# Layer norm, relative-position attention and a four-bit feed-forward in one kernel: other slots for the projection jobs, four relative steps with every group of value products, the input's quantisation a unit ahead

## The chip, the cores and the metric

One core of a Trainium2 chip. The metric is the device time of the kernel in microseconds, lower is better. The times below are of three runs and of one execution that was profiled.

## The reference, cut to what matters

```
x: (4, 512, 128)                        xn = layernorm(x)
q, k, v = xn @ W.T + b                  16 heads of 8 columns
idx  = clip(col - row, -64, 64) + 64    rk = embK[idx]; rv = embV[idx]
logits = q k^T + einsum(q, rk)
w    = softmax(logits)
s    = (w v + einsum(w, rv)) @ Wo.T + bo
fp4_linear(x, w): both sides divided by max|.|/6 of each block of 16,
                  rounded to 0 .5 1 1.5 2 3 4 6, multiplied back, then x @ w.T
g    = silu(fp4_linear(silu(fp4_linear(xn, w_gate)) * fp4_linear(xn, w_up), w_down))
out  = x + s * g
```

## The kernel before

The 2048 rows are cut into 16 units of 128 rows (4 batches of 4 units); each unit has 16 heads, so there are 256 heads, written `n`. All five engines run an order that is written out by hand: after a prologue comes one loop over slots `n`, and in slot `n` each engine does its step for head `n` less a fixed lag and whatever jobs have their offset there. `due(n, offset)` gives the unit for which slot `n` is the given offset from the unit's first head. So an offset of 22 means slot 6 of the following unit; texts below count slots 0 to 15 within a unit, offsets modulo 16. The lag for the exp is 2, for PE's transpose of the probabilities 4, for ACT's copy of it 5.

In every slot PE computes the scores of head `n` (`p_s`, two banks), and transposes the probabilities of head `n`-4 into `p_t` (two banks); DVE (`partial_rows`) adds the relative window `win` and takes the row minimum, `lrow`, `mins` (L919); ACT does the exp (L694) and the copy of a transposed head into the ring `pT` (L702). Every fourth slot (2, 6, 10, 14) has the products with the values for four heads, `pv`, into `p_pv` (L1190). Once a unit, 16 relative steps (`rel_values`, L1213, into `p_rv`) multiply the probabilities with the table of relative values. DVE transposes `p_rv` into `relT`; GpSimd (POOL) masks and adds it and makes `att`.

The relative score terms go per group of four heads: PE `p_r`, ACT copies to `d_rows` (L710), GpSimd two instructions (`steps`, L559, and `d_rows`, L562), a DMA writes them skewed to DRAM and another loads them as `win`. Window columns at the ends of the sequence are cleared by a GpSimd memset (`zero_edge`, L571) for groups of the first and last unit of a batch.

All other PE results, the jobs, share a single bank `p_m`. PE writes job i only when the reader of job i-1 has released the bank (`job_free`, semaphore `m_free`), and the jobs have one order, made by `plan_jobs` from the tables `UNIT_JOBS` and `BATCH_JOBS`. A job's reader, on ACT or DVE, has its place a slot later. The jobs of a unit: xq (transpose of the quantised input; read by ACT, `xqT`), gate and up (two projections; gate read by ACT's tanh and then DVE, up by DVE into `f_g`), ht (three transposes of the quantised hidden rows; ACT, `hqT`), down (ACT's tanh, DVE `ffn_gate`), pvt (four transposes of `pv_sb`; DVE `rinv`, `pv_q`), at (transpose of `att`; ACT `attT`), wo (DVE `y_end`). For a later batch there are xn, q, v and k.

The quantisation of a tile, kind 0 the input (128 columns) and kind 1 the hidden rows (352), is a chain between DVE and GpSimd: DVE maximum, scale, reciprocal; GpSimd `quant_t` (L538); DVE exponent (L945) and `m` (L950); DVE round (L955); GpSimd `finish_quant` (L547, L549).

```
LAG_EXP, LAG_T, LAG_EV, LAG_PV = 2, 4, 5, 10
UNIT_JOBS = {"xq": 7, "gate": 8, "up": 10, "ht": 22, "down": 33, "pvt": 28, "at": 43, "wo": 47}
BATCH_JOBS = {"xn": 3, "q": 5, "v": 18, "k": 20}
RELV_SLOTS = (22,) * 6 + (26,) * 6 + (30,) * 4
```

Of the kernel before, what the change touches and what calls it, by code (L numbers as in the profile page):

```python
# [112 lines left out]
def build(nc, x, Wq, bq, Wk, bk, Wv, bv, Wo, bo, embK, embV, w_gate, w_up, w_down, out):  # L113
# [4 lines left out]
    with ExitStack() as ctx:  # L118
# [54 lines left out]
        xqT = sb("xqT", [P, P])  # L173
        f_e = sb("f_e", [P, F])
# [80 lines left out]
        v_const = sem("vector_constants")  # L255
        v_ln = sem("layernorm_steps")
# [45 lines left out]
        quant = [(xq[:, :], xqT[:, :], xq[:, :], P), (t_a[:, :], t_b[:, :], hq[:, :], F)]  # L302
# [26 lines left out]
        def _(sp):  # L329
# [119 lines left out]
            for n in range(SLOTS):  # L449
# [19 lines left out]
                v = due(n, 42)  # L469
# [172 lines left out]
        def _(act):  # L642
# [89 lines left out]
            for n in range(SLOTS):  # L732
# [32 lines left out]
                b = due_batch(n, BATCH_JOBS["q"] + 1 + 5)  # L765
# [23 lines left out]
                if n == 18:  # L789
# [5 lines left out]
        def _(dve):  # L795
            dve.memset(p_pv[:, :], 0.0).then_inc(v_const, 1)
            dve.memset(eps[:, :], LN_EPS).then_inc(v_const, 1)
            dve.memset(win_zero[:, BRING * GRP * WIN:], 0.0).then_inc(v_zero, 1)
# [184 lines left out]
            for n in range(SLOTS):  # L983
# [3 lines left out]
                u = due(n, 2)  # L987
                if u is not None:
                    quant_scale(0, u)
                u = due(n, 4)  # L990
                if u is not None:
                    quant_exponent(0, u)
                u = due(n, 5)
                if u is not None:
                    quant_round(0, u)
                u = due(n, 15)
                if u is not None:
                    quant_scale(1, u)
# [319 lines left out]
```

## Time and profile before

| | us |
|---|---|
| median of three runs | 512.88 |
| lowest and highest of them | 508.24, 516.21 |
| the profiled execution | 514.48 |
| its span, first to last instruction | 512.8 |
| mean granted TensorE clock in it | 0.983 |

The span is what the profile shows; the time of the same execution is 1.7 us longer. The profile names the engines PE (TensorE matmul), PEld (its weight loads), DVE (VectorE), ACT (ScalarE), POOL (GpSimd) and SP (which issues the DMAs). A matmul in float32 is two instructions in the trace.

### The profile page before, as it was taken

Reading aid. Unit: us, or ns where it says so; the run is one execution under the profiler, and the core shown is the slowest. Engines: PE = TensorE matmul, PEld = TensorE weight load, DVE = VectorE, ACT = ScalarE, POOL = GpSimd, SP = SyncE. Lnnn points to the kernel's source line nnn. Section 1 sums busy time; section 2 is a strip of 40 time slices with the busy share of each in tenths; the row PEclk is TensorE's granted clock in tenths of the full one; section 3 lists DMA queues with packets and bytes.
Section 4 is the critical chain, followed back from the end, with each engine's and each line's share of the span. In section 5 each row is a group of like instructions: output and inputs, shape, how many; then the busy total and the mean of one; then the engine's idle time right before and its main releaser. Section 6 shows DMA issues by size and latency. Waiting matters only on the chain.

```text
span 512.8 us, 16710 instructions
## 1 busy us (share of the span) xinstructions
PE 398.9 (78%) x6431; PEld 314.6 (61%) x6431; DVE 335.5 (65%) x935; ACT 370.0 (72%) x733; POOL 316.3 (62%) x400
## 2 busy tenths in 40 slices
PE   3314887898788887898988886888789898988883
PEld 1103665776667665676757674777667676867662
DVE  6797486584738476584858377675748585848541
ACT  2213796988768976888888886788788888878660
POOL 5464456475674846675766838584857666675444
PEclk9999899999999999999999999999999999999997
DMA  6686553556643454367644353557644443434200
GB/s 177 136 152 160 135 177 102 159 163 153 149 136 88 121 146 123 96 194 184 148 119 121 92 158 104 152 168 165 157 110 111 127 132 119 137 100 117 75 13 17
DMA packets 93196, 66.53 MB, mean 130 GB/s; under 512 B 4988, under 2 KB 92862, under 8 KB 93118
## 3 DMA queue, kind: packets, MB, share of 16 engines
q1 hardware_dynamic: 93118, 65.47, 47.7%
q8 instruction: 52, 0.85, 0.8%
q14 instruction: 26, 0.21, 0.2%
HBM read 42.25 MB, written 23.21 MB: 128 GB/s over the span
## 4 chain that ended last, share of the span: by engine, by line
PE 31%; ACT 26%; issue 17%; DVE 10%; POOL 8%; DMA 5%; SPq 1%; DVEq 0%; ACTq 0%; POOLq 0%
ACT lrow L694 11%; ACT pT L702 8%; PE p_pv L1190 8%; PE p_t L1088 6%; PE p_rv L1213 4%; DVE lrow L919 3%; PE p_m L1088 3%; PE p_s L1162 3%; PE p_m L1252 2%; DMA k_st<-d_parts 2%; PE p_m L1126 2%; POOL d_rows L562 2%; POOL steps L559 1%; PE p_m L1265 1%; ACT f_e L746 1%
## 5 line engine op out<-in xcount | busy, mean ns | idle before, releaser
L919 DVE CUSTOM_DVE_ANT_1 lrow<-p_s,win 128x512 f32<-128x512 f32 x240 | 162.8, 679 | 124.4 <-PE p_s L1162 118.0
L694 ACT ACTIVATE lrow<-lrow,mins 128x512 f32<-128x512 f32 x256 | 187.9, 734 | 3.4 <-DVE mins L919 3.2
L1088 PE MATMUL p_t<-ident,lrow 128*128 128x128 f32 x1024 | 159.3, 278 | 37.8 <-ACT pT L702 36.0
L702 ACT ACTIVATE pT<-p_t 128x512 f32<-128x512 f32 x256 | 155.0, 606 | 4.6 <-PE p_t L1088 4.6
L1088 PEld LDWEIGHTS p_t<-ident,lrow 128*128 128x128 f32 x1024 | 117.8, 142 | 65.2 <-ACT lrow L694 34.5
L1162 PE MATMUL p_s<-k_st,q_st 96*128 96x128 bf16 (+1 forms) x640 | 100.3, 255 | 9.9 <-DVE mins L919 5.2
L562 POOL TENSOR_TENSOR d_rows<-d_rows,steps 128x512 f32<-128x512 f32 x64 | 82.1, 1282 | 5.0
L538 POOL TENSOR_TENSOR f_g<-f_g,qrecip 128x352 f32<-128x352 f32 x16 | 12.6, 786 | 109.5 <-DVE qrecip L938 109.5
L559 POOL TENSOR_TENSOR steps<-band,d_rows 128x512 f32<-128x512 f32 x64 | 68.0, 1062 | 11.9 <-ACT d_rows L710 11.4
L1190 PE MATMUL p_pv<-pT,vv 128*9 128x128 f32 x2048 | 69.1, 276 | 0.7 <-ACT pT L702 0.7
L1162 PEld LDWEIGHTS p_s<-k_st,q_st 96*128 96x128 bf16 x640 | 49.7, 98 | 24.2 <-issue 7.7
L1190 PEld LDWEIGHTS p_pv<-pT,vv 128*9 128x9 f32 x2048 | 49.9, 91 | 12.1 <-issue 10.8
L710 ACT ACTIVATE d_rows<-p_r 128x512 f32<-128x512 f32 x64 | 39.0, 610 | 16.3 <-DMA d_skew<-d_rows 9.9
L1149 PE MATMUL p_r<-rel_k,q_st 96*128 96x128 bf16 x256 | 36.3, 227 | 17.2 <-ACT d_rows L710 11.3
L1149 PEld LDWEIGHTS p_r<-rel_k,q_st 96*128 96x128 bf16 x256 | 26.4, 105 | 26.1 <-ACT d_rows L710 12.0
L778 ACT ACTIVATE attT<-p_m 128x128 f32<-128x128 f32 x16 | 4.4, 277 | 38.2 <-PE p_m L1088 38.2
L919 DVE CUSTOM_DVE_ANT_0 lrow<-p_s,win 128x512 f32<-128x512 f32 x16 | 11.1, 692 | 27.7 <-PE p_s L1162 27.7
L1252 PE MATMUL p_m<-gate_up_w,xqT 128*128 128x352 f32 x64 | 26.3, 494 | 0.0
L1213 PE MATMUL p_rv<-pT,rel_vl 128*32 128x64 f32 x768 | 24.6, 222 | 0.0
L1213 PE MATMUL p_rv<-pT,rel_vr 128*32 128x64 f32 x768 | 24.6, 222 | 0.0
L547 POOL TENSOR_TENSOR f_g<-f_g,t_b 128x352 f32<-128x352 f32 x16 | 14.9, 932 | 13.4 <-DVE f_g L955 13.4
L750 ACT ACTIVATE hqT<-p_m 128x256 f32<-128x256 f32 x16 | 6.1, 384 | 21.8 <-PE p_m L1088 21.8
(144 smaller groups left out, 614.5 us busy)
## 6 DMA issues: line engine op xcount, KB each, us to landing
d_skew<-d_rows SPq DMA_DIRECT2D x64, 256.0 KB, 3.3
win<-d_skew SPq DMA_DIRECT2D x32, 512.0 KB, 4.0
win<-d_skew SPq DMA_DIRECT2D x32, 384.0 KB, 3.5
d_parts<-qk_parts SPq DMA_DIRECT2D x12, 224.0 KB, 4.1
k_st<-d_parts SPq DMA_DIRECT2D x8, 336.0 KB
k_st<-d_parts SPq DMA_DIRECT2D x8, 224.0 KB
d_parts<-qk_parts SPq DMA_DIRECT2D x12, 128.0 KB, 3.6
q_st<-d_parts SPq DMA_DIRECT2D x16, 96.0 KB
```

Of the source, the lines that this page charges most:

```text
L559: pool.tensor_tensor(steps[:, :, :], band[:, :].unsqueeze(1).to_broadcast([P, GRP, P]), rows[:, :, 0:1].to_broadcast([P, GRP, P]), ALU.mul ...
L562: pool.tensor_tensor(rows, rows, steps[:, :, :], ALU.add).then_inc(g_d, 1)
L694: act.activation(lrow[:, n % LRING, :], lrow[:, n % LRING, :], ACT.Exp, bias=mins[:, n % 8:n % 8 + 1], scale=-1.0).then_inc(a_p, 1)
L702: act.activation(pT[:, n % PRING, :, :].rearrange("p a b -> p (a b)"), p_t[n % 2][:, :], ACT.Copy)\
L710: act.activation(d_rows[:, g % DRING, :, :].rearrange("p a b -> p (a b)"), p_r[:, :], ACT.Copy)\
L919: dve.tensor_tensor_reduce(halves[0], halves[1], rel, -1.0, BIG, ALU.add, ALU.min, mins[:, n % 8:n % 8 + 1]).then_inc(v_l, 1)
L1088: return pe.transpose(dst, src, ident[0:rows, 0:rows])
L1149: last = pe.matmul(p_r[:, j * P:(j + 1) * P], stack(g * GRP + j), rel_k[:, :], start=True, stop=True)
L1162: last = pe.matmul(p_s[n % 2][:, i * P:end * P], stack(n), k_st[:, b % 2, h // 2, source[i]:source[i] + (end - i) * P], start=True, stop=True)
L1190: last = pe.matmul(p_pv[32 * j:32 * j + DK + 1, gh * P:(gh + 1) * P], vv[:, b % 2, kind, h, :], pT[:, (g * GRP + j) % PRING, t, :], start= ...
L1213: last = pe.matmul(dst, tab[:, t0:t0 + 4 * DK], pT[:, s0:s0 + NH, tile, q0:q0 + 4], start=(side == 0), stop=(side == 1))
L1252: pe.matmul(p_m[:, 0:F], xqT[:, :], gate_up_w[:, k, :], start=True, stop=True).then_inc(m_full, 1)
```

## The change

The tables get other offsets. In slots of a unit: xq 7 to 4, gate stays in 8, up 10 to 12, ht 6 to 5, down 1 to 9 (of the next unit both, so 8 slots earlier in time), pvt 12 to 1 (5 slots later), at 11 to 13, wo 15 to 0; q from 5 to 6, k from 4 to 6. The 16 relative steps, so far six, six and four in slots 6, 10 and 14, go four each into slots 6, 10, 14 and 2, the slots of the value products. The chain that quantises the input runs for the next unit, `due_x`, with its own tile `x_m` for the exponents (before it borrowed `xqT`). Two DVE steps, exponent and `m`, become `scalar_tensor_tensor` instructions, one with the same tile as both inputs, one with a broadcast column `round_col`. DVE's steps stand in another order within a slot; ACT's copy `pv_sb` stands behind the exp and copy of its slot. The rest are places of readers, DMAs and GpSimd steps that follow the tables.

```
-UNIT_JOBS = {"xq": 7, "gate": 8, "up": 10, "ht": 22, "down": 33, "pvt": 28, "at": 43, "wo": 47}
+UNIT_JOBS = {"xq": 4, "gate": 8, "up": 12, "ht": 21, "down": 25, "pvt": 33, "at": 45, "wo": 48}
-BATCH_JOBS = {"xn": 3, "q": 5, "v": 18, "k": 20}
+BATCH_JOBS = {"xn": 3, "q": 6, "v": 18, "k": 22}
-RELV_SLOTS = (22,) * 6 + (26,) * 6 + (30,) * 4
+RELV_SLOTS = (22,) * 4 + (26,) * 4 + (30,) * 4 + (34,) * 4
-RELV_END = RELV_SLOTS[-1] + 1
+RELV_END = 36
-TAIL = 52
+TAIL = 53
+X_FIRST = {5: 0, 6: 1, 7: 2, 8: 2, 11: 3}
+def due_x(n, place):
+    if n == X_FIRST[place]:
+        return 0
+    u = due(n, place)
+    return u + 1 if u is not None and u + 1 < UNITS else None
...
+        x_m = sb("x_m", [P, P])
+        round_col = sb("round_col", [P, 1])
...
-        quant = [(xq[:, :], xqT[:, :], xq[:, :], P), (t_a[:, :], t_b[:, :], hq[:, :], F)]
+        quant = [(xq[:, :], x_m[:, :], xq[:, :], P), (t_a[:, :], t_b[:, :], hq[:, :], F)]
...  (GpSimd)
-                u = due(n, 3)
+                u = due_x(n, 6)
                     quant_t(0, u, xn[:, u, :])
-                u = due(n, 6)
+                u = due_x(n, 11)
                     finish_quant(0, u)
-                u = due(n, 16)
+                u = due(n, 15)
                     quant_t(1, u, f_g[:, :])
-                u = due(n, 20)
+                u = due(n, 18)
                     finish_quant(1, u)
...  (DVE, in quant_exponent and quant_m)
-                dve.tensor_scalar(m.bitcast(U32), t.bitcast(U32), EXPONENT, None, ALU.bitwise_and)
+                dve.scalar_tensor_tensor(out=m.bitcast(U32), in0=t.bitcast(U32), scalar=EXPONENT, in1=t.bitcast(U32),
+                                         op0=ALU.bitwise_and, op1=ALU.bitwise_and)
-                dve.tensor_scalar(m, m, 1.0, ROUND, ALU.max, ALU.mult)
+                dve.scalar_tensor_tensor(out=m, in0=m, scalar=1.0, in1=round_col[:, :].to_broadcast([P, width]),
+                                         op0=ALU.max, op1=ALU.mult)
...  (DVE, places in the loop: x: max, scale and reciprocal, exponent, m, round)
-  1, 2, 4, 4, 5
+  5, 6, 7, 8, 11 of the unit before
   (hidden rows, the same)
-  12, 15, 17, 17, 19
+  14, 15, 16, 17, 18
```

On DVE in slots 15 to 1 of a plain unit (`y_end` reads the job wo) the order was this:

```order
L919 ISA lrow,mins<-p_s,win 128x512
L919 ISA mins 128x1
L932 TENSOR_SCALAR qscale<-amax 128x22
L1037 STREAM_TRANSPOSE relT<-p_rv 128x512
L938 RECIPROCAL qrecip<-qscale 128x22
L919 ISA lrow,mins<-p_s,win 128x512
L919 ISA mins 128x1
L1016 TENSOR_TENSOR y_end<-p_m,bo_row 128x128
L919 ISA lrow,mins<-p_s,win 128x512
L919 ISA mins 128x1
L945 TENSOR_SCALAR t_b<-f_g 128x352
```

In the changed kernel the same slots on DVE read:

```order
L934 ISA lrow,mins<-p_s,win 128x512
L934 ISA mins 128x1
L947 TENSOR_SCALAR qscale<-amax 128x22
L953 RECIPROCAL qrecip<-qscale 128x22
L934 ISA lrow,mins<-p_s,win 128x512
L934 ISA mins 128x1
L958 SCALAR_TENSOR_TENSOR t_b<-f_g 128x352
L934 ISA lrow,mins<-p_s,win 128x512
L934 ISA mins 128x1
L964 SCALAR_TENSOR_TENSOR t_b<-t_b,round_col 128x352
L1018 TENSOR_TENSOR y_end<-p_m,bo_row 128x128
```

The reader of wo moved from slot 0 to slot 1 and stands behind both quantisation steps. On PE in slots 0 and 1 the jobs were none and down, wo having gone in slot 15:

```order
L1088 MATMUL p_t<-ident,lrow 128x128 x4
L1295 MATMUL p_m<-wT,attT 128x128
L1149 MATMUL p_r<-rel_k,q_st 128x128 x2
L1162 MATMUL p_s<-k_st,q_st 128x128
L1162 MATMUL p_s<-k_st,q_st 128x384
L1088 MATMUL p_t<-ident,lrow 128x128 x4
L1149 MATMUL p_r<-rel_k,q_st 128x128 x2
L1162 MATMUL p_s<-k_st,q_st 128x128
L1162 MATMUL p_s<-k_st,q_st 128x384
L1088 MATMUL p_t<-ident,lrow 128x128 x4
L1265 MATMUL p_m<-down_w,hqT 128x128 x3
```

On PE in the changed kernel wo is in slot 0 and pvt in slot 1, with the value products of slot 2 behind it:

```order
L1100 MATMUL p_t<-ident,lrow 128x128 x4
L1307 MATMUL p_m<-wT,attT 128x128
L1161 MATMUL p_r<-rel_k,q_st 128x128 x2
L1174 MATMUL p_s<-k_st,q_st 128x128
L1174 MATMUL p_s<-k_st,q_st 128x384
L1100 MATMUL p_t<-ident,lrow 128x128 x4
L1100 MATMUL p_m<-ident,pv_sb 128x128 x4
L1174 MATMUL p_s<-k_st,q_st 128x128
L1174 MATMUL p_s<-k_st,q_st 128x384
L1100 MATMUL p_t<-ident,lrow 128x128 x4
L1202 MATMUL p_pv<-pT,vv 9x128 x16
```

Wo and pvt now follow each other from slot to slot, where wo was followed by an empty slot 0. The same holds on PE for gate and down in slots 8 and 9; before, slot 9 had no job. The changed kernel there:

```order
L1100 MATMUL p_t<-ident,lrow 128x128 x4
L1264 MATMUL p_m<-gate_up_w,xqT 128x352
L1161 MATMUL p_r<-rel_k,q_st 128x128 x2
L1174 MATMUL p_s<-k_st,q_st 128x128
L1174 MATMUL p_s<-k_st,q_st 128x384
L1100 MATMUL p_t<-ident,lrow 128x128 x4
L1277 MATMUL p_m<-down_w,hqT 128x128 x3
```

Down moved in directly behind gate.

## Rows read from the trace of the kernel before

**Rows 1.** The page's first part: busy us, share of the span, instructions.

```profile
PE 398.9 (78%) x6431; PEld 314.6 (61%) x6431; DVE 335.5 (65%) x935; ACT 370.0 (72%) x733; POOL 316.3 (62%) x400
```

**Rows 2.** Waits, whole span: who waited for whom, us, times, longest.

```profile
ACT attT L778 <- PE p_m L1088: 38.2, 16, 3.7
PE p_t L1088 <- ACT pT L702: 36.0, 84, 1.8
...
PE p_m L1088 <- DVE f_g L1023: 12.3, 14, 0.9
```

**Rows 3.** Busy time by stretch of unit 13, slot 2 to slot 2.

```profile
core 0: us, PE busy (x) PEld busy (x) DVE busy (x) ACT busy (x) POOL busy (x), PEclk, DMA share, GB/s
414.94:424.79 9.85, 8.58 (x159) 6.58 (x158) 8.26 (x23) 8.49 (x19) 8.45 (x12) 1.00 0.46 149
424.79:427.97 3.18, 2.40 (x16) 1.58 (x17) 2.13 (x6) 3.18 (x8) 2.87 (x6) 1.00 0.23 57
427.97:431.11 3.14, 3.14 (x88) 2.55 (x89) 0.16 (x2) 2.53 (x5) 2.84 (x4) 1.00 0.50 170
431.11:434.44 3.33, 2.44 (x22) 1.93 (x21) 2.26 (x6) 1.52 (x4) 1.03 (x1) 1.00 0.31 69
434.44:435.54 1.10, 0.85 (x7) 0.59 (x7) 1.07 (x5) 1.10 (x3) 0.00 (x0) 1.00 0.58 193
435.54:437.76 2.22, 2.22 (x70) 1.95 (x71) 0.54 (x2) 2.22 (x5) 0.00 (x0) 1.00 0.75 238
437.76:441.36 3.60, 3.39 (x39) 3.11 (x36) 3.39 (x11) 2.53 (x6) 1.74 (x2) 1.00 0.43 141
```

**Rows 4.** Timeline, unit 13, slot 7: start, us, engine, instruction [idle before].

```profile
423.94 0.33 PE L1088 MATMUL p_m<-ident,xq 128*128 128x128 f32 x1 [0.30 <-POOL xq L549]
...
424.54 0.27 ACT L740 ACTIVATE xqT<-p_m 128x128 f32<-128x128 f32 x1
```

**Rows 5.** Timeline, unit 13, slot 11.

```profile
431.93 0.52 DVE L1023 TENSOR_TENSOR f_g<-f_g,p_m 128x352 f32<-128x352 f32 x1
...
432.59 0.30 PE L1088 MATMUL p_m<-ident,att 128*128 128x128 f32 x1 [0.88 <-DVE f_g L1023]
```

**Rows 6.** Timeline, unit 13, slot 1.

```profile
413.61 0.28 DVE L1016 TENSOR_TENSOR y_end<-p_m,bo_row 128x128 f32<-128x128 f32 x1
...
413.95 0.82 PE L1265 MATMUL p_m<-down_w,hqT 128*128 128x128 f32 x5 [0.23 <-DVE y_end L1016]
```

**Rows 7.** Timeline, two places where DVE and GpSimd run together.

```profile
279.98 1.05 POOL L559 TENSOR_TENSOR steps<-band,d_rows 128x512 f32<-128x512 f32 x1
...
280.63 0.54 DVE L955 SCALAR_TENSOR_TENSOR xq<-xq,xqT 128x128 f32<-128x128 f32 x1
...
281.10 1.28 POOL L562 TENSOR_TENSOR d_rows<-d_rows,steps 128x512 f32<-128x512 f32 x1
...
492.49 0.79 POOL L538 TENSOR_TENSOR f_g<-f_g,qrecip 128x352 f32<-128x352 f32 x1 [12.14 <-DVE qrecip L938]
...
493.24 0.45 POOL L623 TENSOR_TENSOR y_end<-y_end,ffn_gate 128x128 f32<-128x128 f32 x1
...
493.31 0.58 DVE L945 TENSOR_SCALAR t_b<-f_g 128x352 uint32<-128x352 uint32 x1 [0.75 <-POOL f_g L538]
```

**Rows 8.** Two source lines, whole span: ns shortest/median/longest, first and last start.

```profile
L955 DVE SCALAR_TENSOR_TENSOR xq<-xq,xqT x16: 278/540/903, 54.0 to 474.1; 128x128 f32<-128x128 f32 x16
...
L950 DVE TENSOR_SCALAR t_b<-t_b x16: 502/1242/1247, 75.3 to 493.9; 128x352 f32<-128x352 f32 x16
```

**Rows 9.** Timeline, unit 8, slot 5: ACT behind the job q.

```profile
281.39 0.69 ACT L667 ACTIVATE qk<-p_m,bias_col 128x512 f32<-128x512 f32 x1 [0.63 <-PE p_m L1126]
...
282.65 0.71 ACT L694 ACTIVATE lrow<-lrow,mins 128x512 f32<-128x512 f32 x1
```

**Rows 10.** Busy time by stretch: units 4 and 5, slot 2 to slot 2.

```profile
161.44:189.65 28.21, 24.09 (x396) 19.00 (x395) 17.89 (x52) 23.98 (x49) 19.63 (x26) 1.00 0.45 125
189.65:221.24 31.59, 24.78 (x407) 19.67 (x405) 22.07 (x61) 22.98 (x47) 21.03 (x24) 1.00 0.41 122
```

**Rows 11.** Timeline, unit 3, first head of a group.

```profile
138.00 0.69 DVE L919 CUSTOM_DVE_ANT_1 lrow<-p_s,win 128x512 f32<-128x512 f32 x1 [2.67 <-issue]
```

More of the change, by code:

```diff
@@ L782, in _ @@
                     copy_probs(n - LAG_EV)
+                v = due(n, 24)
+                if v is not None:
+                    act.wait_ge(t_pv, 2 * GRP * (v + 1))
+                    act.activation(pv_sb[:, :], p_pv[:, :], ACT.Copy).then_inc(a_pv, 1)
                 if n % GRP == 2 and n // GRP + AHEAD < GROUPS:
                     copy_rel(n // GRP + AHEAD)
-                if n == 16:
+                if n == 15:
                     act.wait_ge(g_etab, 2)
@@ L985, in _ @@
                     partial_rows(n)
-                u = due(n, 2)
+                u = due(n, 16)
                 if u is not None:
[L989 to L998, printed above, removed]
+                    quant_exponent(1, u)
                 u = due(n, 17)
                 if u is not None:
-                    quant_exponent(1, u)
-                u = due(n, UNIT_JOBS["down"] + 1)
+                    quant_m(1, u)
+                u = due(n, 18)
                 if u is not None:
-                    dve.wait_ge(a_otanh, u + 1)
-                    if u >= 2:
-                        dve.wait_ge(g_end, 2 * (u - 2) + 1)
-                    dve.scalar_tensor_tensor(out=ffn_gate[:, u % 2, :], in0=ffn_e[:, :], scalar=1.0, in1=p_m[:, 0:P],
-                                             op0=ALU.add, op1=ALU.mult).then_inc(m_free, 1)
+                    quant_round(1, u)
                 v = due(n, UNIT_JOBS["wo"] + 1)
@@ L1045, in _ @@
                     dve.tensor_copy(pv_q[:, :, :], pvt[:, :, 0:DK]).then_inc(m_free, 1)
-                u = due(n, 9)
+                v = due(n, RELV_END)
+                if v is not None:
+                    dve.wait_ge(t_rv, RELV_STEPS * (v + 1))
+                    if v:
+                        dve.wait_ge(g_att, 5 * v)
+                    dve.transpose(relT[:, :, :, :].rearrange("p h i d -> p (h i d)"), p_rv[:, :]).then_inc(v_rel, 1)
+                u = due_x(n, 5)
+                if u is not None:
+                    quant_max(0, u, xn[:, u, :])
+                u = due_x(n, 6)
+                if u is not None:
+                    quant_scale(0, u)
+                    quant_recip(0, u)
+                u = due_x(n, 7)
+                if u is not None:
+                    quant_exponent(0, u)
+                u = due_x(n, 8)
+                if u is not None:
+                    if u == 0:
+                        dve.wait_ge(v_round, 1)
+                    quant_m(0, u)
+                u = due_x(n, 11)
+                if u is not None:
+                    quant_round(0, u)
+                u = due(n, UNIT_JOBS["gate"] + 1)
                 if u is not None:
@@ L1053, in _ @@
                                              op0=ALU.add, op1=ALU.mult).then_inc(m_free, 1)
+                u = due(n, UNIT_JOBS["down"] + 1)
+                if u is not None:
+                    dve.wait_ge(a_otanh, u + 1)
+                    if u >= 2:
+                        dve.wait_ge(g_end, 2 * (u - 2) + 1)
+                    dve.scalar_tensor_tensor(out=ffn_gate[:, u % 2, :], in0=ffn_e[:, :], scalar=1.0, in1=p_m[:, 0:P],
+                                             op0=ALU.add, op1=ALU.mult).then_inc(m_free, 1)
+                u = due(n, UNIT_JOBS["up"] + 1)
+                if u is not None:
+                    job_full(dve, "up", u)
+                    dve.tensor_tensor(f_g[:, :], f_g[:, :], p_m[:, 0:F], ALU.mult).then_inc(m_free, 1)
+                u = due(n, 14)
+                if u is not None:
+                    dve.wait_ge(m_free, JOB[("up", u)] + 1)
+                    quant_max(1, u, f_g[:, :])
+                u = due(n, 15)
+                if u is not None:
+                    quant_scale(1, u)
+                    quant_recip(1, u)
                 for e, tab in enumerate((rel_vl, rel_vr)):
-                    if n == 13 + 2 * e:
+                    if n == 12 + 8 * e:
                         dve.wait_ge(s_vt, 16 * 2)
```

64 lines of the change are left out of this document (14 added, 50 removed).

## Prediction

> **What bounds the kernel now.** I read the page first. PE, the busiest engine, is busy 78% of the span [rows 1]; none is full, so I went to the waits. PE waits 36.0 us before the transposes of the probabilities for ACT's copies (84 times), and 12.3 us in 14 equal pieces of 0.9 us for the DVE product that reads the up projection [rows 2]. So time is lost where the engines take turns, and what counts is each slot, not a sum.
>
> I therefore cut one unit (16 heads, 16 slots) of the undisturbed middle at the starts of PE's `p_t` transposes, one per slot [rows 3]: from slot 2 of one unit to slot 2 of the next it takes 26.42 us. A slot's own work can be read where PE has no idle: slot 10 (products, six relative steps, up) takes 3.14 us, slot 14 (products, four steps) 2.22 us; slot 13 takes 1.10 us though it holds only scores and transposes, because a light slot costs what ACT needs for one exp and one copy. PE and ACT are coupled within about a slot: while PE is in a heavy slot ACT runs dry, in the light ones PE waits for ACT. That is what the change wants to even out.
>
> **The change part by part, slot by slot.** It removes no PE or ACT work. I rebuild the stretches of [rows 3] with the new contents; each slot runs from one `p_t` transpose to the next.
>
> Slots 2 to 7, now 9.85 us. New: slot 2 as slot 14 is now, 2.22; slot 3 without job 0.8; slot 4 with the xq transpose 0.8; slot 5 limited by ACT (xqT begins 0.60 after its transpose and takes 0.27 [rows 4], then exp and copy follow) 1.6; slot 6 again 2.22; slot 7, ACT late by the hqT copies, 0.9. Sum 8.5, a gain of 1.3.
>
> Slots 8 and 9, now 3.18. Slot 8 keeps the gate, 1.35. Slot 9 gets down right behind gate. The gate's bank is read by DVE in slot 9, after that slot's score row, and down must wait. It is the pattern that slot 11 shows now: transposes start at 431.11, DVE has the score row and then reads the bank at 431.93 for 0.52, and the next job starts at 432.59, 1.45 us after the slot's start [rows 3, 5]. Down, from 413.95 to the next transposes at 414.94, takes 1.0 [rows 3, 6]. With 0.25 for the port (below) slot 9 is 2.7. Sum 4.05, a loss of 0.85.
>
> Slots 10 to 12, now 3.14 and most of 3.33: slot 10 becomes 2.22, slot 11 0.8, slot 12 with up 1.33. Sum 4.35 against 6.47 (3.14 + 3.33). A gain of 2.1.
>
> Slots 13 and 14, now 1.10 + 2.22. At still stands one slot behind up, so the 0.9 us wait only moves: 1.9 + 2.22 = 4.1, a loss of 0.8. So far 21.0 us from slot 2 to slot 15, where there are 22.8 now: 1.8 us won in each unit.
>
> Slots 15 to 1, now 3.60 [rows 3]. Here pvt (slot 1) stands right behind wo (slot 0). Wo's bank is freed by `y_end` on DVE in slot 1, and in DVE's order the exponent (slot 0) and the `m` step (slot 1) of the hidden quantisation now stand ahead of it, the exponent waiting for GpSimd's `f_g` product, only a slot after the reciprocal that this waits for. The chain, counted from the start of slot 15: score row, scale and reciprocal end at 1.3; GpSimd's product takes 0.79 and ends at 2.2; then GpSimd goes straight on to `steps` (1.05) and `d_rows` (1.28) [rows 7].
>
> What do DVE's two new forms cost there? The diff turns them from tensor-scalar into scalar-tensor-tensor with a second input in SBUF. The row of that kind now is the x rounding: it starts at 280.63 while GpSimd's `steps` runs from 279.98 to 281.03, and ends at 281.17, 0.14 us behind it; the shortest of the sixteen takes 0.28 [rows 8]. The tensor-scalar at 493.31, released by GpSimd's product, finds GpSimd's next instruction already running (493.24 to 493.69) and ends 0.2 behind it [rows 7]. So both forms stand still until GpSimd's running instruction ends, and the new one then needs 0.37 more for 352 columns where the old needs about 0.2.
>
> The Trainium skill has this as a rule: its page "SBUF — State Buffer" (section "Who interferes with whom") says that a DVE instruction with two SBUF inputs contends with a GpSimd instruction that reads SBUF, and that whoever is second blocks. By that rule the new forms do not avoid GpSimd; the row of the x rounding agrees. No row shows whether the same tile given twice as input, as in the new exponent, counts as two; if it did not, the first rival below would hold.
>
> With the block, then: exponent ends at 3.6 (2.2, wait for `steps` until 3.2, 0.37), score row until 4.2, `d_rows` ends near 4.8 (it had to wait for the exponent in its turn), `m` at 5.2, `y_end` (0.28 [rows 6]) at 5.5, pvt starts at 5.55 and the next slot 0.65 later: 6.2. In the units whose next group has a window edge, GpSimd first clears it (0.3), which touches no second port: the exponent slips in, `m` waits for `steps` alone, and I get 5.15. Of the 15 transitions 7 have that edge (units 3, 4, 7, 8, 11, 12, 15).
>
> Unit: 21.0 + 6.2 = 27.2 us, or 26.15 with an edge, against 26.42. Over the kernel 8 x 0.78 - 7 x 0.27 = **+4.4 us**. The bounds: without any block `y_end` ends near 4.2 and the stretch is 5.0, so 26.0 everywhere, -6 us; if each of the three DVE waits costs 0.3 more than I count, +13 us more.
>
> **Batch jobs.** Units 4 and 5 now take 28.21 and 31.59 [rows 10], 1.8 and 5.2 over a plain one. Q now stands in slot 5: ACT waits 0.63 for it, then copies and casts until the next exp, 1.26 us in all [rows 9], and does that beside PE's heavy slot 6, where it would idle otherwise (in the heavy slot 10 ACT is busy 2.53 of 3.14 us [rows 3]). Moved to slot 6, behind the products and four steps, q (0.9 after the 2.22) ends some 3 us into the slot; ACT's wait of about 1.1 and its 1.26 us fall into the light slots 7 and 8: +2.4 for q. Xn in slot 3 is followed by xq in slot 4, which must wait for two ACT copies, +1.2. Together 3.6, and +0.5 for the second cast, now in light slot 11: 4.1 against 1.8, a loss of 2.3. The other unit: v no longer waits for the read of down's bank, xq waits for the seven value writes as k does now, k in slot 6 pushes ACT like q: about 5.0 to 5.5 against 5.2, nothing to 0.3 won or lost. I take 2.1 for each of three batches: **+6.3 us**; bounds 0 (all of it hidden in a heavy slot, as now) and +11.
>
> **The rest.** Quantising x a unit ahead takes its chain out of slots 1 to 5. DVE is not waited for there: the 1.2 us that the `m` step on `t_b` takes [rows 8] lies in slot 1 while PE and ACT go on. I count it as nothing; its cover is that DVE may be two slots late. Its new place is slots 7 and 8, beside GpSimd's chain for `att`, and the 0.25 us above is its price. The memset and the new column are in the start's shadow. Window loads: at 138.00 DVE had waited 2.67 us, put down to nothing on an engine, ahead of the first head of a group [rows 11], which is a window that had not landed. The group needed in slot 8 gets its `d_rows` about 1.5 us earlier in relation, so of such stalls (two, in units 3 and 11) I take **-1.5 us**, bounds -4 and +3. The tail: pvt of the last unit now stands behind wo of the one before, down and ht swap sides; as many microseconds are won as lost, 0, at most 1 either way.
>
> **Sum.** 4.4 + 6.3 - 1.5 = +9.2 us on the profiled execution, 514.5 us (its span is 512.8), so 523.7. It lies 1.6 us over the median of the three runs; on the median, 512.9, that is **522 us**. A difference under 2%, 10 us, is about what a measurement of this kernel cannot tell from none.
>
> **The rivals.**
> First, the new DVE forms run beside GpSimd (or GpSimd is late enough) and the balancing wins. For it: heavy slots shrink from 3.14 to 2.22 and 1.8 us are won in 13 slots of 16. Against it: the x rounding's row [rows 7]. Units of 26.0 give -6, and with a batch cost of 0 to +6: 505 to 513. If moreover wo's bank were free in time, as it nearly is now for down (0.23 us of wait, [rows 6]), units of 24.6 would give -27, 487 us; that needs `y_end` a whole slot earlier than I make it. Half of it, a pvt wait of under 1 us and units near 25.4, gives -15 and some 499.
>
> Second, a plain success: only the batch term fails to show and the window stalls vanish: 4.4 - 5 = no change, 512.
>
> Third, on the slow side, one mechanism: pvt behind `y_end` behind the blocked DVE steps. If GpSimd is later than I think by one instruction in slots 15 to 1 (its next, 1.05 or 1.28 us, gets ahead of the exponent in edge units too), all 15 units are 27.2 to 27.8: +12 to +20, with the batches 530 to 537. It decides from the point where the pvt wait in slot 1 passes 2 us.
>
> Fourth, windows: with GpSimd's finishing steps and the end of `y` all in slot 2, `d_rows` of slot 5 comes later by 2 us; if its write and load then land after DVE wants them, each unit loses up to 1 us, 535. Slot by slot I find 2 us to spare.
>
> **Chances.** As summed, 514 to 530 us, 0.45. The first rival at 505 to 513, 0.10, and with wo's bank free early, 487 to 502, 0.20; the second 0.07, the third 0.13, the fourth 0.05. The main case is split by the 2% bounds (502.6 and 523.2), 0.25 of it within and 0.20 above. So faster 0.20, within 2% 0.42, slower 0.38. The range that leaves out no more than 2 in 10 is 500 to 533.
>
> **What the profile of the changed kernel would show.** Right: a plain unit of 26 to 27.3 us; in slot 1 PE idle for 2 us or more before the `pv_sb` transposes, put down to DVE `y_end`, and units alternating by the window edge; in slot 9 a wait of about 1 us before down, released by DVE `f_g`; the old 0.9 us before at still there; the exponent and `m` instructions longer than 0.51 us wherever GpSimd runs; ACT's waits before attT down from 2.4 us (38.2 in 16, [rows 2]). Wrong: exponent and `m` of 0.51 us throughout, a pvt wait under 1 us, units near 25. I would be wrong also if ACT's slack were more than the one slot that I count with, since then the heavy slots now would cost nothing and nothing could be won by evening them out.

## The result and the profile after

The changed kernel takes 532.3 us (median of four runs, 528.7 to 536.3) beside 514.6 us for the kernel before in the same job (508.2 to 517.8): a ratio of 1.043, interval 1.027 to 1.058. The forecast was 522, a ratio of 1.018. The profiled execution took 536.3 us, with a span of 534.4 us and a mean granted TensorE clock of 0.943, where it was 0.983.

The page's busy line, which answers to [rows 1], and the row of the granted clock (tenths in 40 slices) of the changed kernel:

```profile
PE 406.7 (76%) x6431; PEld 329.5 (62%) x6431; DVE 327.7 (61%) x936; ACT 373.0 (70%) x733; POOL 319.6 (60%) x400
...
PEclk9999999999998989999898979979898989798997
```

PE has the same 6431 instructions as before, yet they take 7.8 us more and its weight loads 14.9 us more. The same row of the kernel before:

```profile
PEclk9999899999999999999999999999999999999997
```

Before, two of the 40 slices are under 9, the fifth and the last; now 12 are, all from the thirteenth slice on. Next, the waits, which answer to [rows 2]:

```profile
ACT pT L716 <- PE p_t L1100: 50.5, 26, 3.7
...
PE p_m L1100 <- DVE y_end L1018: 33.8, 15, 3.1
...
ACT attT L788 <- PE p_m L1100: 24.4, 16, 7.2
...
PE p_t L1100 <- ACT pT L716: 19.0, 29, 1.7
...
PE p_m L1277 <- DVE f_g L1057: 13.3, 15, 2.3
PE p_m L1100 <- DVE f_g L1069: 12.3, 14, 0.9
```

PE's waits before the transposes, which the change wants to remove, fell from 36.0 us in 84 to 19.0 in 29. In their place PE waits 33.8 us for `y_end` before the `pv_sb` transposes and 13.3 us for `f_g` before down; the old 0.9 us before at is unchanged. Now unit 13 in the stretches of [rows 3]:

```profile
433.59:443.17 9.58, 9.34 (x176) 7.67 (x174) 5.83 (x20) 6.42 (x14) 6.84 (x9) 0.86 0.34 106
443.17:446.94 3.77, 2.98 (x24) 2.38 (x24) 2.52 (x9) 2.89 (x7) 3.46 (x6) 1.00 0.41 139
446.94:451.41 4.47, 4.47 (x90) 3.66 (x89) 2.41 (x8) 4.47 (x9) 1.32 (x4) 1.00 0.22 63
451.41:455.45 4.04, 3.16 (x79) 2.64 (x77) 2.26 (x6) 2.88 (x7) 2.12 (x2) 1.00 0.67 209
455.45:462.18 6.73, 3.91 (x36) 3.48 (x34) 4.69 (x11) 5.12 (x10) 3.22 (x3) 0.85 0.42 120
```

The stretches are slots 2 to 7, 8 and 9, 10 to 12, 13 and 14, and 15 to 1. The unit takes 28.59 us, against 26.42. Two of the five stretches have a granted clock under 1: slots 15 to 1, with the wait in slot 1, and slots 2 to 7, which follow such a wait. The wait itself, in the timeline of slot 1 of unit 14:

```profile
457.59 1.04 POOL L573 TENSOR_TENSOR steps<-band,d_rows 128x512 f32<-128x512 f32 x1
457.66 1.35 DVE L958 SCALAR_TENSOR_TENSOR t_b<-f_g 128x352 uint32<-128x352 uint32 x1 [0.34 <-POOL f_g L552]
...
458.71 1.43 POOL L576 TENSOR_TENSOR d_rows<-d_rows,steps 128x512 f32<-128x512 f32 x1
...
458.94 0.68 DVE L934 CUSTOM_DVE_ANT_1 lrow<-p_s,win 128x512 f32<-128x512 f32 x1
459.54 0.08 DVE L934 DVE_READ_ACCUMULATOR2_ANT mins<- 128x1 f32 x1
459.54 0.98 DVE L964 SCALAR_TENSOR_TENSOR t_b<-t_b,round_col 128x352 f32<-128x352 f32 x1
...
460.45 0.28 DVE L1018 TENSOR_TENSOR y_end<-p_m,bo_row 128x128 f32<-128x128 f32 x1
...
460.87 1.09 PE L1100 MATMUL p_m<-ident,pv_sb 128*128 128x128 f32 x4 [2.82 <-DVE y_end L1018]
```

This is the predicted chain, link by link: the exponent starts 0.07 us behind GpSimd's `steps` and ends 0.38 us after it; `m` (L964) starts beside `d_rows` and ends 0.38 us after it; then comes `y_end`; then PE, idle for 2.82 us. What I had not predicted follows. The next two rows are slot 2, with the same 75 PE instructions in both, of unit 14 and of unit 6 (columns as in [rows 3]; the one after ACT, DVE and POOL is the granted clock):

```profile
462.18:466.25 4.07, 4.07 (x75) 3.15 (x73) 1.45 (x5) 1.21 (x2) 2.46 (x4) 0.50 0.41 122
226.35:228.56 2.21, 2.21 (x75) 1.95 (x73) 1.45 (x5) 1.21 (x2) 0.79 (x1) 1.00 0.98 299
```

PE is busy for the whole of both. At a clock of 0.50, the 1.2 GHz level, the slot takes 4.07 us; at 2.4 GHz it takes 2.21. In units 3 to 15 PE idles for 1.8 to 3.1 us before the `pv_sb` transposes, and 12 of these 13 waits have a stretch of half clock, 3.4 or 6.8 us long, at or just behind them; unit 6 is the exception. The `pv_sb` transposes themselves take 1.09 us in unit 14 and 0.63 in unit 6.

Summed over units 1 to 14 (392.7 us before, 414.9 after, from PE's first `p_t` transpose of each slot), with the forecast of the same 14 units and two experiments told below:

| slots (us; behind "before", the differences to it) | before | forecast | measured | filler | old forms |
|---|---|---|---|---|---|
| 2 to 7, batch work and windows in them | 162.6 | -13.4 | -2.4 | -22.9 | -17.6 |
| 8, 9 | 44.7 | +11.9 | +9.6 | +10.1 | +11.4 |
| 10 to 12 | 89.7 | -29.7 | -26.0 | -24.8 | -24.6 |
| 13, 14 | 46.0 | +10.9 | +9.6 | +13.9 | +9.7 |
| 15 to 1 | 49.8 | +29.1 | +31.4 | +31.4 | +21.4 |
| sum | 392.7 | +8.8 | +22.2 | +7.8 | +0.3 |

Of the 13.4 us that the forecast lacks, 11.0 are in slots 2 to 7. The rest is 3.7 in slots 10 to 12, 2.3 in slots 15 to 1, and -3.6 in the others. The forecast column holds the batch and window terms of the whole kernel; 2.3 us of them are for q of the first of the three batches, which runs in unit 0, outside these units.

### The profile page after: what moved, and what is told of

It reads as the page before. It is cut to its first block, busy times and chain, and to the rows that moved or that the text cites. A ratio compares the mean times of both kernels' runs of the same rounds, so it can differ in the third digit from the quotient of the medians.

```text
span 534.4 us, 16697 instructions
## 1 busy us (share of the span) xinstructions
PE 406.7 (76%) x6431; PEld 329.5 (62%) x6431; DVE 327.7 (61%) x936; ACT 373.0 (70%) x733; POOL 319.6 (60%) x400
## 4 chain that ended last, share of the span: by engine, by line
PE 43%; DMA 15%; issue 14%; DVE 9%; POOL 9%; ACT 6%; SPq 3%; DVEq 0%; POOLq 0%; ACTq 0%
PE p_t L1100 11%; DMA d_skew<-d_rows 10%; PE p_pv L1202 10%; PE p_s L1174 6%; PE p_rv L1225 5%; PE p_m L1100 3%; DMA win<-d_skew 3%; PE p_m L1277 2%; ACT lrow L708 2%; PE p_m L1264 2%; DVE t_b L964 2%; POOL steps L573 2%; ACT pT L716 2%; POOL d_rows L576 1%; PE p_m L1138 1%
## 5 line engine op out<-in xcount | busy, mean ns | idle before, releaser
L934 DVE CUSTOM_DVE_ANT_1 lrow<-p_s,win 128x512 f32<-128x512 f32 x240 | 164.1, 684 | 161.8 <-PE p_s L1174 158.8
L1100 PE MATMUL p_t<-ident,lrow 128*128 128x128 f32 x1024 | 162.4, 283 | 19.2 <-ACT pT L716 19.0
L1100 PEld LDWEIGHTS p_t<-ident,lrow 128*128 128x128 f32 x1024 | 123.4, 146 | 37.5 <-ACT lrow L708 19.5
L576 POOL TENSOR_TENSOR d_rows<-d_rows,steps 128x512 f32<-128x512 f32 x64 | 85.2, 1331 | 5.0
L1202 PE MATMUL p_pv<-pT,vv 128*9 128x128 f32 x2048 | 77.1, 298 | 0.4 <-ACT pT L716 0.4
L1202 PEld LDWEIGHTS p_pv<-pT,vv 128*9 128x9 f32 x2048 | 53.5, 97 | 15.5 <-issue 11.7
L1161 PE MATMUL p_r<-rel_k,q_st 96*128 96x128 bf16 x256 | 36.2, 226 | 18.0 <-ACT d_rows L724 11.9
L552 POOL TENSOR_TENSOR f_g<-f_g,qrecip 128x352 f32<-128x352 f32 x16 | 12.6, 786 | 51.7 <-DVE qrecip L953 51.7
L561 POOL TENSOR_TENSOR xq<-xq,x_m 128x128 f32<-128x128 f32 x16 | 7.3, 456 | 53.9 <-DVE xq L970 53.9
L1100 PE MATMUL p_m<-ident,pv_sb 128*128 128x128 f32 x64 | 12.7, 333 | 33.8 <-DVE y_end L1018 33.8
L561 POOL TENSOR_TENSOR f_g<-f_g,t_b 128x352 f32<-128x352 f32 x16 | 14.9, 934 | 38.2 <-DVE f_g L970 38.2
L1100 PEld LDWEIGHTS p_m<-ident,pv_sb 128*128 128x128 f32 x64 | 8.3, 165 | 36.9 <-issue 36.9
L552 POOL TENSOR_TENSOR xq<-xn,qrecip 128x128 f32<-128x128 f32 x16 | 6.4, 402 | 31.7 <-DVE qrecip L953 31.7
```

The costliest lines, as they stand in the source:

```text
L561: pool.tensor_tensor(t, t, m, ALU.subtract).then_inc(g_q[kind], 1)
L576: pool.tensor_tensor(rows, rows, steps[:, :, :], ALU.add).then_inc(g_d, 1)
L934: dve.tensor_tensor_reduce(halves[0], halves[1], rel, -1.0, BIG, ALU.add, ALU.min, mins[:, n % 8:n % 8 + 1]).then_inc(v_l, 1)
L1100: return pe.transpose(dst, src, ident[0:rows, 0:rows])
L1161: last = pe.matmul(p_r[:, j * P:(j + 1) * P], stack(g * GRP + j), rel_k[:, :], start=True, stop=True)
L1202: last = pe.matmul(p_pv[32 * j:32 * j + DK + 1, gh * P:(gh + 1) * P], vv[:, b % 2, kind, h, :], pT[:, (g * GRP + j) % PRING, t, :], start= ...
```

## The experiments

Ratios are against the kernel before in the same job, with 95% intervals; its medians were 512.9 us in the first job (four kernels), 518.3 in the second (four), 511.7 in the third (three) and 515.7 in the last. The changed kernel itself ran in a job of its own, beside 514.6; gains against it are given by the medians below, and for the kernels of the first job they come out 1 to 3 us larger by the ratios.

**Filler work in the wait.** Sixteen transposes of the identity into the `p_t` bank that is free, ahead of PE's wait in slot 1. They add work and keep PE from idling.

```
+                    if n < HEADS:
+                        pe.wait_ge(a_t, n - LAG_T)
+                        for _ in range(16):
+                            turn(p_t[(n - LAG_T + 1) % 2][:, 0:P], ident[:, :])
                     job_free(pe, "pvt", v)
```

> The changed kernel with 16 transposes of the identity on PE in slot 1, into the bank of the next head's probabilities, ahead of the wait for pvt's bank (1.7 us of PE work that is overwritten; nothing else changed, the result is the same). The wait itself stays. Theory (the clock falls because PE idles over 2 us in slot 1): clock mean back to 0.98 or more, slot 2 back from 3.4 to 4 us to 2.2, 12 times; units with a short wait lose up to 0.8 us to the filler; 515 to 523 us. Rival (slot 2 is long for another reason, say late probabilities): 532 to 542 us.

520.5 us, ratio 1.015 (1.008 to 1.021). The stretch of unit 14 from slot 2 to 7, and its slot 2:

```profile
450.52:458.89 8.37, 8.15 (x190) 7.36 (x187) 6.40 (x20) 6.43 (x14) 6.29 (x8) 1.00 0.40 121
450.52:452.73 2.21, 2.21 (x75) 1.95 (x73) 1.45 (x5) 1.21 (x2) 0.79 (x1) 1.00 0.23 68
```

224 more transposes make the kernel 11.8 us faster by the medians. Slot 2 is 2.21 us in every unit but those with batch work, and slots 15 to 1 together are as long as in the changed kernel (81.2 us in both). So what went is the half clock. Over the 14 units that leaves +7.8 us, with +8.8 forecast, but the sums agree better than their parts. Slots 2 to 7 gained 9.5 us more than forecast, for one thing because the window stalls of the kernel before in units 3 and 11, 4.7 us in these slots, are gone where I had taken 1.5; the other stretches lost 8.4 us more, 4.3 of them in slots 13 and 14 of unit 6, where PE idled for 3.6 us ahead of the at transpose while DVE waited 3.5 us for a window.

**The old DVE forms.** Exponent and `m` as `tensor_scalar` again, all else as changed.

```
-                dve.scalar_tensor_tensor(out=m.bitcast(U32), in0=t.bitcast(U32), scalar=EXPONENT, in1=t.bitcast(U32), ...
+                dve.tensor_scalar(m.bitcast(U32), t.bitcast(U32), EXPONENT, None, ALU.bitwise_and)
-                dve.scalar_tensor_tensor(out=m, in0=m, scalar=1.0, in1=round_col[:, :].to_broadcast([P, width]), ...
+                dve.tensor_scalar(m, m, 1.0, ROUND, ALU.max, ALU.mult)
```

> The changed kernel with the two DVE steps as tensor-scalar instructions again. Theory (both forms stand still until GpSimd's running instruction ends; the old one then needs about 0.2 instead of 0.37 us): 0.3 to 0.4 us less per unit in slot 1, 524 to 530 us. Rival (the new forms run beside GpSimd and help): slower than the changed kernel by 10 us or more, over 540.

516.0 us, ratio 1.006 (1.003 to 1.010): 16.3 us less than the changed kernel, where I had expected 524 to 530. The two hidden-row steps (ns shortest/median/longest), first in the changed kernel:

```profile
L958 DVE SCALAR_TENSOR_TENSOR t_b<-f_g x16: 519/1351/1414, 73.8 to 513.7; 128x352 uint32<-128x352 uint32 x16
...
L964 DVE SCALAR_TENSOR_TENSOR t_b<-t_b,round_col x16: 525/977/999, 75.7 to 514.3; 128x352 f32<-128x352 f32 x16
```

and with the old forms:

```profile
L958 DVE TENSOR_SCALAR t_b<-f_g x16: 344/792/1174, 74.4 to 490.8; 128x352 uint32<-128x352 uint32 x16
...
L963 DVE TENSOR_SCALAR t_b<-t_b x16: 345/696/833, 76.1 to 491.2; 128x352 f32<-128x352 f32 x16
```

Both forms stand still beside GpSimd, as I had argued, but undisturbed the new ones take 0.52 us where the old take 0.34, and as medians they are 0.56 and 0.28 us longer. Slots 15 to 1 lose 10 us over 14 units; PE's idle time before `pv_sb` falls to 1.5 and 2.5 us, and only 2 of 13 waits have a half clock beside them, which fits the rest of the gain, in slots 2 to 7. The Trainium skill, page "SBUF — State Buffer", section "Who interferes with whom", names `tensor_scalar` as a form that can contend with GpSimd and two SBUF inputs as another way to contend; the longest of both forms here, 1.17 and 1.41 us, agree, and it gives no reason to expect a gain from the exchange.

**`y_end` ahead of exponent and `m`.** Only DVE's order in slot 1; wo stays in slot 0.

```
+                v = due(n, UNIT_JOBS["wo"] + 1)      (y_end, now the first)
                 u = due(n, 16)
                     quant_exponent(1, u)
-                v = due(n, UNIT_JOBS["wo"] + 1)
```

> The changed kernel, wo still in slot 0, but in DVE's slot 1 y_end ahead of the m step. Theory: the exponent's block stays, that of m (0.7 to 1.3 us) and its 0.5 us leave the wait of pvt, slot 1 is 2.5 to 3 us, the clock falls less often; 505 to 518 us. If the block on the m step were not what holds y_end, there is under 0.5 us a unit to gain, 525 or more.

513.5 us, ratio 1.005 (1.0005 to 1.009). The wait shrinks, but stays:

```profile
PE p_m L1100 <- DVE y_end L1009: 22.8, 15, 3.1
```

The score row of slot 1 is still ahead of `y_end`, and it waits for the exponent of slot 0. Six of the 13 waits in units 3 to 15 are down to 1.1 to 1.3 us and have no half clock behind them; of the other seven, 1.9 to 3.1 us, three have one.

**Wo a slot earlier.** The same order, and wo in slot 15 (`"wo": 47`), where it stood before the change.

> The changed kernel with the job wo back in slot 15 and its reader y_end on DVE in slot 0, ahead of the exponent, so that pvt in slot 1 finds the bank free. Theory (pvt waits behind y_end, and PE's clock falls after that idle time): slot 1 shrinks from about 4 us to 1.2 to 1.5, slot 2 goes back to 2.2 us, the clock's mean from 0.94 to 0.98 or more; plain units 24.5 to 25.5 us, the kernel 480 to 495 us. Rival (the loss comes from q and k in slot 6 or from the new DVE forms): under 10 us gained, 522 or more.

503.8 us, ratio 0.983 (0.977 to 0.990). Slot 1 is 1.12 us in plain units, these take 24.3 to 25.0 us, and the wait for `y_end` is gone but for 1.4 us in unit 7. Two others come up:

```profile
PE p_m L1277 <- DVE f_g L1057: 24.2, 15, 4.6
...
DVE lrow L934 <- issue: 9.7, 7, 2.8
...
DVE lrow L934 <- DMA win<-d_skew: 5.4, 4, 2.7
```

DVE now waits for windows, and down, which stands right behind gate's read on DVE, waits longer with it. So the changed kernel's loss hangs on this one pair, wo and pvt in adjacent slots: 28.5 us by the medians from a shift of one slot and one exchange of order.

**The same with the old forms** (both edits).

> The kernel with wo back in slot 15 and y_end in slot 0, and with the two DVE steps as tensor-scalar again. Alone the first gave 504 us, the second 516, against 532. Theory (the old forms helped by shortening the wait of pvt and so keeping the clock up): with that wait gone little is left for them, 498 to 504 us. Rival (the new forms cost their own 16 us wherever they stand): 485 to 492 us.

504.5 us, ratio 0.973 (0.967 to 0.978). By ratios 5.6 us less than with the new forms, which the two intervals hardly tell apart: with the wait gone, the forms cost about a third of the 16.3 us that they cost behind it, or less.

**Down a slot later, at a slot later.** Added one after the other: `"down": 26`, then `"at": 46`.

> The same with down in slot 10, behind the value products, and not directly behind gate. Theory: down's wait for the DVE read of gate (24 us in 15 in the kernel with wo moved, 0.9 us each where no window was late) is gone; slot 10 takes 3 us where 2.2; net 0.5 to 1 us less per unit, 487 to 495 us. Rival (the windows, which come too late when units are short, bound slots 8 to 10): no gain, 498 to 504.

505.3 us, ratio 0.974 (0.969 to 0.980): nothing, where I had expected 487 to 495. Down's wait is gone, but the time of slots 8 and 9 came back in slots 10 to 14, and the waits for windows grew (9, 3.6 us the longest):

```profile
PE p_m L1098 <- DVE f_g L1067: 17.3, 14, 3.1
...
DVE lrow L934 <- issue: 14.8, 9, 3.6
...
DVE lrow L934 <- DMA win<-d_skew: 7.3, 5, 4.4
```

> The same with at in slot 14 too, behind the products, so that it does not wait 0.9 us for the read of up (12.3 us in 14). Theory: 5 to 12 us less than with down alone, 480 to 487 us; part is given back where wo in slot 15 waits for ACT to copy attT. Rival (windows bound): the same as with down alone.

499.0 us, ratio 0.961 (0.954 to 0.967). The plain units 12 to 14 take 24.15 us, but units 2, 3, 6, 7, 10 and 11 take 25.7 to 28.1.

**Steps alone.** The kernel before with the relative steps in four slots of four, nothing else.

```
-RELV_SLOTS = (22,) * 6 + (26,) * 6 + (30,) * 4
+RELV_SLOTS = (22,) * 4 + (26,) * 4 + (30,) * 4 + (34,) * 4
```

> The kernel before with one part of the change alone: four relative steps in each of the four product slots. Theory: slots 6 and 10 lose 0.23 us each, slot 2 gains 0.47, and PE bounds all three, so nothing is won: 510 to 516 us. Rival (evening out the heavy slots is worth something by itself since ACT runs dry in them): 5 us or more gained, under 508.

508.8 us, ratio 0.981 (0.974 to 0.988), 9.6 us by the medians. The rival held: the evening out of the steps is worth some 2% alone. A plain unit, and slots 2 to 7 of unit 4, which has the batch job q, and of unit 12, which has none:

```profile
412.02:437.59 25.57, 22.70 (x397) 18.41 (x395) 17.40 (x52) 21.62 (x44) 16.98 (x22) 1.00 0.47 132
157.88:169.49 11.61, 9.90 (x181) 7.70 (x180) 8.60 (x24) 10.42 (x23) 10.23 (x16) 1.00 0.42 118
386.49:396.13 9.64, 8.76 (x175) 6.94 (x174) 8.10 (x23) 8.50 (x19) 8.49 (x12) 1.00 0.43 120
```

**Windows a slot earlier**, in the version of 499.0 us: GpSimd's `d_rows_of` at the first slot of a group in place of the second, the write at its second in place of the third.

```
-                if n % GRP == 1 and AHEAD <= n // GRP + AHEAD - 1 < GROUPS:
+                if n % GRP == 0 and AHEAD <= n // GRP + AHEAD - 1 < GROUPS:
                     d_rows_of(n // GRP + AHEAD - 1)
-                if n % GRP == 2 and AHEAD < g <= GROUPS:
+                if n % GRP == 1 and AHEAD < g <= GROUPS:
                     write_d(g - 1)
```

> The version with wo, down and at moved and the old forms, whose plain units take 24.16 us, with GpSimd's d_rows one slot earlier (first slot of a group in place of the second) and the write of the rows to memory one slot earlier. Theory (the windows arrive late in the units where the key and query parts are loaded too, and in units 2, 6, 7, 10, 11, which take 1.5 to 4 us more than a plain one): one slot, 1.5 us, of margin for 14 late windows whose waits sum to 21 us on DVE: 8 to 12 us less, ratio to the kernel before 0.94 to 0.945, waits of DVE's score row for windows under 10 us. Rival (the chain write, load, write over the two areas in memory binds, and an earlier write only waits for the load before it): ratio 0.958 to 0.963, waits unchanged. Second rival (d_rows a slot earlier comes ahead of GpSimd's steps for x and f_g and delays those): plain units above 24.5 us.

486.4 us, ratio 0.950 (0.944 to 0.956), the fastest of all: 5% under the kernel before and 9% under the changed one by ratios. Against the version that it starts from the medians say 12.6 us; by the ratios it is 5.4, since the kernel before was 6.7 us slower in that version's job. The spans of the two profiles differ by 12.0 us, all of it in units that aren't plain. Clock 0.993. Its waits for windows, and unit 13:

```profile
DVE lrow L934 <- issue: 9.7, 9, 2.6
...
DVE lrow L934 <- DMA win<-d_skew: 3.0, 3, 1.5
```

```profile
394.72:418.86 24.14, 22.23 (x397) 18.60 (x396) 18.52 (x52) 21.57 (x44) 16.83 (x22) 1.00 0.47 138
```

**And a third area in memory** for the skewed rows (`SRING = 3`).

> As the run with the windows a slot earlier, and three areas in memory for the skewed rows in place of two, so that a write no longer waits for the load of two groups before. If the two areas bind: 4 to 10 us less than the run with the earlier windows alone, and this run shows the ratio 0.94. If the earlier place alone frees the windows: no difference between the two beyond 1 us. If neither (the loads themselves are slow beside the loads of the query and key parts): both at 0.958 to 0.963.

489.3 us, ratio 0.957 (0.951 to 0.963). No gain; the two areas were not what held the windows.

**Batch jobs q and k in slot 5**, in the version of 499.0 us (`"q": 5, "k": 21`).

> The version with wo, down and at moved and the old forms, with the batch jobs q in slot 5 (in place of 6) and k in slot 5 (in place of 6), so that neither shares the slot of the value products and ACT's copies of them run beside the heavy slot 6. My prediction's reading (in slot 6 ACT's copies of q fall into light slots, 2.4 us for q; k likewise): the unit with q goes from 28.8 to some 27 us and the one with v and k from 29.5 to 28.5, three batches: 6 to 9 us less, ratio 0.943 to 0.95. Rival (the cost is ACT's and PE's own work, wherever it stands): both units within 0.5 us of what they are, ratio 0.958 to 0.963.

504.5 us, ratio 0.985 (0.978 to 0.992). The rival held, nearly. Slots 2 to 7 of units 4 and 5 with q and k in slot 5:

```profile
160.02:172.32 12.30, 10.11 (x182) 7.70 (x181) 7.31 (x22) 10.14 (x22) 8.96 (x13) 1.00 0.52 145
188.13:201.71 13.58, 10.54 (x187) 8.29 (x185) 9.20 (x32) 9.66 (x21) 8.35 (x11) 1.00 0.53 150
```

and with them in slot 6, in the version of 499.0 us:

```profile
157.25:169.65 12.40, 9.94 (x183) 7.78 (x181) 7.33 (x24) 10.17 (x22) 10.76 (x16) 1.00 0.56 147
185.98:199.64 13.66, 10.37 (x186) 8.35 (x185) 9.73 (x33) 9.66 (x21) 10.08 (x14) 1.00 0.49 142
```

0.1 us, not 2.4. Slots 10 to 12 of unit 4 win another 0.5 (5.88 us against 6.39), so that the unit takes 28.11 us in place of 28.73. In both places the batch work costs 4 and 5 us over the 8.34 of a plain unit. By the ratio this kernel is even slower than the one that it starts from, by 3.9 us in the two profiles' spans: units 1, 6, 11 and 14 take 1.0 to 2.8 us more (unit 1 with two stretches of half clock in it), unit 7 2.1 less, and DVE's waits ahead of the score row that are put down to `issue` rose from 15.6 to 23.1 us. Why the moved jobs do that I have not traced.

**Steps and early windows in the kernel before.** The last two gains without any of the moved jobs.

> The kernel before with two edits alone: the relative steps evened out to four in a slot (measured 0.981 by itself) and the windows a slot earlier (d_rows and the write), which took 12 us from the version with wo, down and at moved. If the jobs' slots of their own are worth what the plain units say (24.16 us against 25.6 with the steps alone), this kernel stays 1.4 us a unit above that version: 496 to 503 us at a kernel before of 512, ratio 0.968 to 0.978, DVE's waits for windows gone from 13 to under 5 us. Rival: nearly all of the gain of the best version comes from steps and windows, and the jobs' slots give nothing: ratio 0.95 to 0.955, plain units under 24.8 us.

508.5 us, ratio 0.986 (0.981 to 0.992), which neither theory gave: nothing beyond the steps alone. The waits for windows (13.4 us in 6 with the steps alone) are gone, but a plain unit grew from 25.57 us to 26.56 or 26.25, all of it in slots 15 to 1 (3.15 us there, now 4.17 or 3.86). Between slots 15 and 1 of unit 13, in this kernel:

```profile
431.85 1.28 POOL L562 TENSOR_TENSOR d_rows<-d_rows,steps 128x512 f32<-128x512 f32 x1
...
432.25 0.91 DVE L932 TENSOR_SCALAR qscale<-amax 128x22 f32<-128x22 f32 x1
...
434.30 0.94 PE L1265 MATMUL p_m<-down_w,hqT 128*128 128x128 f32 x6 [0.48 <-DVE y_end L1016]
```

and with the steps alone:

```profile
435.26 0.17 DVE L932 TENSOR_SCALAR qscale<-amax 128x22 f32<-128x22 f32 x1
...
436.66 0.87 PE L1265 MATMUL p_m<-down_w,hqT 128*128 128x128 f32 x6
```

A slot earlier, `d_rows` runs while DVE wants its small scale step: 0.91 us in place of 0.17, behind which `y_end` and down are late. The same edit is worth 5 to 12 us in one schedule and nothing in the other, where it takes the windows' stalls away and gives about as much back over all units.

## Why the prediction was wrong, step by step

**The mechanism was right.** Each of the five stretches of a unit came out near what I had rebuilt where the clock held: slots 2 to 7 8.36 (forecast 8.5), 8 and 9 3.77 (4.05), 10 to 12 4.47 (4.35), 13 and 14 4.04 (4.1), and 15 to 1 together +31.4 us over 14 units (+29.1). The last agrees partly by luck: I counted a wait in every unit from 1 to 15, but it first occurs in unit 3, since wo of unit 0 runs there. The 13 stretches with the wait grew by 2.4 us each, where mine come to 2.0 on the average. PE idles for 1.8 us in front of five of the seven units with a window edge (4, 8, 11, 12, 15) and for 2.8 in front of those without; the edge units 3 and 7, with 2.9 and 3.1 us, don't fit.

**The step that failed is the first of the list**, "New: slot 2 as slot 14 is now, 2.22". I priced slot 2 by a row that had a busy PE in front and a granted clock of 1.00, and put a wait of over 2 us ahead of it. In 12 units slot 2 ran wholly or partly at the 1.2 GHz level; without batch work it took 3.3 to 4.1 us there, not 2.22. Summing slots 2 to 7 of the units with a dip above the same units with the filler gives 18.6 us in units 3 to 14 (1.1 to 2.2 each). The filler took 11.8 us out of the time; the window stall in unit 6 (slots 13 and 14 took 8.37 us instead of 4.04) took some of that back. That the forecast of these units lacks 13.4 us and not 18.6 is due to errors the other way: with the clock held, slots 2 to 7 come to -22.9 us, not -13.4. My bounds for the chain had no term for what PE does after waiting. The Trainium skill, page "TensorE: Matmul & The Clock Gate", section "What's actually happening", says that a TensorE that idles falls to half its clock; the pair of rows of slot 2 agrees, 4.07 against 2.21 us. The trace of the kernel before shows a half clock behind a wait, too. In unit 3, behind the wait for a window of [rows 11], PE idled for 2.11 us, and 1.3 us after it resumed the granted clock fell to 0.50 (the line of the timeline, then the row of the stretch):

```profile
138.76 0.39 PE L1162 MATMUL p_s<-k_st,q_st 96*128 96x128 bf16 x2 [2.11 <-DVE mins L919]
```

```profile
140.08:143.49 3.41, 3.41 (x75) 3.01 (x63) 1.25 (x5) 0.75 (x3) 2.54 (x4) 0.50 0.62 186
```

I should have priced this in the main case and in the third rival, both with a wait of over 2 us.

**The third rival** gave 530 to 537 and the place of the wait, decided by 2 us, and the wait was 2.8. But its mechanism, GpSimd one instruction later so that all edge units lose their advantage, isn't there: five of seven keep it, and the stretch 15 to 1 is as in the main case. Its number came out through the clock.

**The new forms.** I added 0.37 against 0.2 after the block and took both as blocked: right in kind. Undisturbed they take 0.52 against 0.34, so the size of the difference was right too. What was missing is again what the difference triggers, 16.3 us in all.

**Batch jobs**, forecast +6.3 us. With the clock held (old forms) units 4 and 5 cost 12.38 and 13.19 in slots 2 to 7, 4.0 and 4.8 over 8.34, and slots 10 to 12 of unit 4 another 0.5, where I had put the second cast: 9.4 in a batch against 7.0 before, so some +7 for three if the first is like the others. The size was right, of each unit too; the reason for q's part was not, since moving q and k back to slot 5 wins 0.1 us in slots 2 to 7. Nor is it the evening out of the heavy slots: with the steps alone the unit with q still costs 1.97 us over a plain one in slots 2 to 7 (11.61 against 9.64), as before (1.80). What is left is the other moved jobs. Slots 5 to 7 take 2.6 us more than in a plain unit with q in slot 6 (old forms), 2.5 with q in slot 5, and 0.7 with the steps alone; in the first two ht stands in slot 5, in the third in slot 6. No run here moves ht by itself, so this cause stays open.

**Windows**, forecast -1.5. The stalls of units 3 and 11 (3.2 and 1.5 us in slots 2 to 7) are gone; in unit 2 two stretches are 1.9 and 1.5 us longer, put down to PE's scores, and whether a window is behind that I did not settle. In the versions of 499 to 505 us, with the windows' old places, the stalls came back.

**Steps.** I gave no price to the evening out alone; it has one, -1.9%. The changed kernel has this gain in it and loses some 6% beside it.

## What to carry to other kernels

Here nearly every wait of PE of 1.8 to 3.1 us cost 1.1 to 2.2 us beyond its length. So price the instructions behind such a wait at half the clock too, from a row that shows them so, and if the wait can't be removed, try filling it with work that nobody needs. Two jobs that share one bank in adjacent slots make the second wait for whatever stands ahead of the first one's reader on its engine, so read that engine's order, and put the reader first or leave an empty slot. When one wait is removed, look at once for what was hidden behind it (here, windows), and don't expect an edit to keep its worth in another schedule.

## What the runs showed of the hardware

The half clock comes with short waits: at or behind 12 of 13 waits of 1.8 to 3.1 us in the changed kernel, 2 of 13 of 1.5 to 2.5 us with the old forms and 3 of 13 of 1.1 to 3.1 us with `y_end` first. It isn't the wait's length alone: 2.82 us had none behind it in unit 6 and one in five others. A GpSimd instruction beside DVE can be the one that gets longer: `d_rows` takes 1.28 us in [rows 7] and 1.43 in the timeline above, where it starts 0.30 us before the exponent's end.
